# A two-layer graph network on one core: layer 0's scatter and basis products put into one block, h normalised in pieces, coefficients in one TensorE pass

## What was changed

h is made and stored in five pieces of two node tiles: statistics, square root, normalisation, ReLU and store of one piece follow each other, with other work between. ScalarE clears G in pieces between these steps, and the last part of G that the temporaries held is cleared by ScalarE and no longer by VectorE. The first eight gathers wait only for the stored h and the flag `wide`. The coefficients are made from fp32r operands: the one-hot columns are exact, `w_comp` is split in a high and a low part side by side, so that there is one product of 64 columns for four tiles; VectorE then copies the high half, adds the low half and multiplies by norm. The basis products stand in the same block as the scatter and are unrolled; the first two basis pieces are loaded when `coef`, whose memory they take, is free of its first 128 tiles, and the first is split when TensorE has done the last scatter product. The bias is added on GpSimd after the eighth piece. At the turn from the first half of the nodes to the second, VectorE makes one piece of the next half before it takes the five banks out.

```diff
     def gathers(eng, rows_free, per_tile):
         for t in range(T):
             q = t % ROWS
-            eng.wait_ge(rows_free, (t + 1) * per_tile)
+            wait(eng, rows_free, (t - ROWS + 1) * per_tile)
             eng.indirect_dma_start(rows[:, q, :], None, h0_rows,
...
         @block.sync
             eng.wait_ge(h_out, stored)
+            eng.wait_ge(coef_free, 1)
+            for g in range(ROUNDS * pieces):
+                b, c = divmod(g % pieces, KC)
+                wait(eng, lo_at, 2 * (g - 1))
+                eng.dma_start(wb[:, g % 2, :], bases[b, c * P:(c + 1) * P, :]).then_inc(wb_in[g % 2], 16)
...
         @block.gpsimd
-            eng.wait_ge(type_at, 3)
...
+            eng.wait_ge(norm_at, 3 * NT // 2)
+            eng.memset(flat[:, A_CUT:A_CUT + 3250], 0.0).then_inc(g_zero, 1)
+            eng.memset(flat[:, A_CUT + 3250:TEMP_AT], 0.0).then_inc(g_zero, 1)
...
+            eng.wait_ge(bias_in, 32)
+            eng.wait_ge(used, 8)
+            for t in range(NT):
+                eng.tensor_tensor(x1[:, t, :], x1[:, t, :], bias[:, :], ALU.add).then_inc(biased, 1)
...
         @block.scalar
+            for i in range(NT // 2):
+                own = slice(2 * i, 2 * i + 2)
+                eng.wait_ge(stat, 4 * i + 4)
+                eng.activation(std[:, own], mv[:, own, 1:2].squeeze(2), ACT.Sqrt, bias=eps)\
+                    .then_inc(std_at, 1)
+                z += STEP
+                clear(z, min(z + STEP, A_CUT))
+                for t in (2 * i, 2 * i + 1):
+                    eng.wait_ge(norm_at, 3 * i + 2 + t % 2)
+                    eng.activation(h0[:, t, :], h0[:, t, :], ACT.Relu).then_inc(h_at, 1)
...
+            eng.wait_ge(l0_mm, 1)
+            for g in range(ROUNDS * pieces):
+                s = g % 2
+                wait(eng, used, g - 1)
+                eng.wait_ge(wb_in[s], 16 * (g // 2 + 1))
+                eng.activation(wb_hi[:, s, :], wb[:, s, :], ACT.Copy).then_inc(hi_at, 1)
+                if g == 0:
+                    eng.wait_ge(g_done, 1)
+                eng.activation(g_hi[:, s, :], g_part(*divmod(g, pieces)), ACT.Copy).then_inc(hi_at, 1)
...
         @block.tensor
-                    mm = eng.matmul(coef_ps[:, 2 * c + h, first:first + width],
-                                    hot[:, n % 4, j * P:(j + 1) * P], wc[:, 0:width], start=True,
-                                    stop=True)
+                    eng.matmul(coef_part(n * QT + j), hot[:, n % 4, j * P:(j + 1) * P],
+                               wc_hl[:, :, :].rearrange("p h c -> p (h c)"), start=True, stop=True)\
+                        .then_inc(coef_mm, 1)
...
         @block.vector
+            def coefs(k):
...
+                eng.tensor_copy(own.rearrange("p (g q) b -> p g (q b)", q=QT), part[:, :, 0, :])\
+                    .then_inc(coef_at, 1)
...
+                eng.tensor_tensor(own.rearrange("p (g q) b -> p g (q b)", q=QT),
+                                  own.rearrange("p (g q) b -> p g (q b)", q=QT), part[:, :, 1, :],
+                                  ALU.add).then_inc(coef_at, 1)
...
+                eng.tensor_tensor(own, own, norm_sb[:, g0 * QT:g1 * QT].unsqueeze(2)
+                                  .to_broadcast([P, n * QT, NB]), ALU.mult).then_inc(coef_at, 1)
...
+            for i in range(2, NT // 2):
+                statistics(i)
+                eng.wait_ge(base_done, 6)
+                type_rows(i - 2)
+                normalise(i)
...
+            for n in range(EARLY + 3, HOTS):
                 type_rows(n)
+                if n % 2 == 0:
+                    coefs((n - EARLY - 3) // 2)
+            eng.wait_ge(coef_at, 3)
+            for k in range(ROWS):
+                build_s(eng, k, k, dst_rel[:, k:k + 1]).then_inc(s_at, 1)
+            for k in range((HOTS - EARLY - 2) // 2, COEFS):
+                coefs(k)
...
-            eng.memset(flat[:, TEMP_AT:ET_AT], 0.0).then_inc(g_zero, 1)
...
+            for r in range(ROUNDS):
+                for g in range(r * pieces + 2 * (r > 0), (r + 1) * pieces):
+                    low_parts(g)
+                if r + 1 < ROUNDS:
+                    low_parts((r + 1) * pieces)
+                eng.wait_ge(used, (r + 1) * pieces)
+                eng.wait_ge(biased, NT)
+                for k in range(TR):
+                    own = x1[:, r * TR + k, :]
+                    eng.tensor_tensor(own, own, b_ps[0:NP, k, :], ALU.add).then_inc(got, 1)
+                if r + 1 < ROUNDS:
+                    low_parts((r + 1) * pieces + 1)
```

More of the change, by code:

```diff
@@ L58 @@
 ET_AT = H0_AT - TQ * P
-TEMP_AT = ET_AT - P - 4 * 512 - 1024
+TEMP_AT = ET_AT - P - 2 * R - 4 * 512 - 1024
 def wait(eng, sem, value):
@@ L115, in gnn_kernel @@
             small = sbuf(st, "small", [P, 1024])
-            hot = sbuf(st, "hot", [P, 4, 512])
+            hot = sbuf(st, "hot", [P, 4, 512], F32R)
+            wc_hl = sbuf(st, "wc_hl", [P, 2, QT * NB], F32R)
             sel_r = sbuf(st, "sel_r", [QT, P], F32R)
@@ L121, in gnn_kernel @@
             h0 = sbuf(st, "h0", [NP, NT, D])
-            first_parts = (small, hot, sel_r, et, et_r, h0)
+            first_parts = (small, hot, wc_hl, sel_r, et, et_r, h0)
         with ExitStack() as st:
@@ L125, in gnn_kernel @@
             with ExitStack() as st2:
[L126 to L131, removed]
+                layer0_stages(nc, st2, sbuf, psum, sem, G, first_parts, x1, src_idx, dst_idx, dst_row,
+                              dst_rel, win_node, coef, iota, ident, wide, src_t, dst_t, norm_t, etype,
+                              w_comp, x_v, h0_v, h0_rows, bases, h_bias)
         layer0.close()
@@ L155, in gnn_kernel, with layer0_stages @@
                          beta, out_v)
[L158 to L165, removed]
+def layer0_stages(nc, st, sbuf, psum, sem, G, first_parts, x1, src_idx, dst_idx, dst_row, dst_rel,
+                  win_node, coef, iota, ident, wide, src_t, dst_t, norm_t, etype, w_comp, x_v, h0_v,
+                  h0_rows, bases, h_bias):
+    ROUNDS = 2
+    TR = NT // ROUNDS
+    W = TR * NP
+    pieces = NB * KC
+    with ExitStack() as scatter:
+        rows = sbuf(scatter, "rows", [P, ROWS, D])
+        S = sbuf(scatter, "S", [P, ROWS, NB, WN])
+        zero = sbuf(scatter, "zero", [P, 1])
+        node = sbuf(scatter, "l0_node", [P, 1])
+    wb = coef[:, :, :].rearrange("p t b -> p (t b)")[:, 0:2 * D].rearrange("p (s n) -> p s n", s=2)
+    wb_hi = sbuf(st, "wb_hi", [P, 2, D], F32R)
+    wb_lo = sbuf(st, "wb_lo", [P, 2, D], F32R)
+    g_hi = sbuf(st, "g_hi", [P, 2, W], F32R)
+    g_lo = sbuf(st, "g_lo", [P, 2, W], F32R)
+    bias = sbuf(st, "bias0", [NP, D])
+    small, hot, wc_hl, sel_r, et, et_r, h0 = first_parts
     flat = G[:, :, :, :].rearrange("p c b n -> p (c b n)")
     HOTS = -(-TQ // QT)
-    TYPE_BANKS = 3
-    EARLY = 5
+    TYPE_BANKS = 2
+    PART = QT * NB
+    COEFS = -(-TQ // 8)
+    EARLY = 3
     def temp(at, n, parts=P):
@@ L205, in scatter_layer0 @@
     type_ps = ps[:, 1:1 + TYPE_BANKS, :]
-    coef_ps = ps[:, 4:8, :]
+    b_ps = ps[:, 0:TR, :]
     idx_in = sem(st, "idx_in")
@@ L239, in scatter_layer0, with coef_part, g_part @@
     zero_at = sem(st, "zero_at")
+    wc_at = sem(st, "wc_at")
     g_zero = sem(st, "g_zero")
-    A_CUT = 15000
-    stored = 32 * (NT // 2)
+    l0_mm = sem(st, "l0_mm")
+    g_done = sem(st, "g_done")
+    coef_free = sem(st, "coef_free")
+    bias_in = sem(st, "bias0_in")
+    biased = sem(st, "biased")
+    wb_in = [sem(st, f"wb_in{i}") for i in range(2)]
+    hi_at = sem(st, "bases_hi_at")
+    lo_at = sem(st, "bases_lo_at")
+    used = sem(st, "wb_used")
+    got = sem(st, "got")
+    A_CUT = TEMP_AT - 6500
+    STEP = 2048
+    ZEROS = 3 + NT // 2 + 1 + 3 + 2
+    stored = 32 * (NT // 2)
+    def coef_part(g):
+        at = (3 + g // 8) * 512 + g % 8 * 2 * PART if g < 40 else 384 + (g - 40) * 2 * PART
+        return ps[:, at // 512, at % 512:at % 512 + 2 * PART]
+    def g_part(r, m):
+        b, c = divmod(m, KC)
+        return G[:, c, b, r * W:(r + 1) * W]
     def cols_of(n):
@@ L289, in _ @@
             eng.wait_ge(h_out, stored)
+            eng.wait_ge(coef_free, 1)
[3 more added lines that the diff above has]
+                eng.dma_start(wb[:, g % 2, :], bases[b, c * P:(c + 1) * P, :]).then_inc(wb_in[g % 2], 16)
+                if g == 1:
+                    eng.wait_ge(l0_mm, 1)
+                    for own in NP_CUTS:
+                        eng.dma_start(bias[own, :], h_bias.partition_broadcast(own.stop - own.start))\
+                            .then_inc(bias_in, 16)
         @block.gpsimd
@@ L308, in _ @@
                               pattern=[[-1, P]], channel_multiplier=R).then_inc(made, 1)
-            eng.wait_ge(type_at, 3)
-            step = -(-(TEMP_AT - A_CUT) // 4)
-            for z in range(A_CUT, TEMP_AT, step):
-                eng.memset(flat[:, z:min(z + step, TEMP_AT)], 0.0).then_inc(g_zero, 1)
+            eng.wait_ge(norm_at, 3 * NT // 2)
```

(175 more changed lines are left out.)

88 lines of the change are left out of this document (removed).

## The program it belongs to

```python
h = jnp.maximum(_layernorm(x, axis=-1), 0.0)
weight = jnp.einsum('rb,bio->rio', w_comp, bases)
h_rel = jnp.einsum('ni,rio->rno', h, weight)
msg = h_rel[etype, src] * norm
out = jax.ops.segment_sum(msg, dst, num_segments=n_nodes) + h_bias
x = x + out
# then layer 1: a normalised h, an edge MLP (two layers with mish), a segment sum and a node MLP
```

## Where the time went without the edit

| what | us |
| --- | --- |
| time, median of three runs (lowest to highest) | 1540.61 (1539.81 to 1542.25) |
| the profiled execution's own time | 1539.24 |
| its span in the profile | 1537.5 |
| TensorE (PE) busy with products | 1385.0 |
| VectorE (DVE) busy | 1006.8 |
| ScalarE (ACT) busy | 869.6 |
| GpSimd (POOL) busy | 501.6 |

### Profiler output for the unedited kernel

One profiled execution on the slowest core, in us unless ns is written; L12 is line 12 of the kernel. 1 busy time (PEld: TensorE's weight loads), 2 busy tenths in 40 slices (PEclk: granted clock), 3 DMA queues, 4 the chain that ended last, 5 costly groups with the idle time before them and its releaser, 6 DMA issues. The chain is left out here.

```text
span 1537.5 us, 24128 instructions
## 1 busy us (share of the span) xinstructions
PE 1385.0 (90%) x7450; PEld 1159.6 (75%) x7450; DVE 1006.8 (65%) x1840; ACT 869.6 (57%) x764; POOL 501.6 (33%) x519
## 2 busy tenths in 40 slices
PE   6788887899899694899999999999999999995994
PEld 4677776677677472688888888888888888884773
DVE  6677776544444662577777777777777777752346
ACT  5100000333333232598888888888888888883551
POOL 3677775400000103333333333333333333201520
PEclk9999999999999796899999999999999999996997
DMA  6577776222222445333333333333323332203002
GB/s 143 156 204 206 206 206 175 77 75 77 65 76 69 131 125 147 99 95 97 95 85 87 90 91 87 87 97 96 89 86 86 89 93 85 62 1 111 0 0 67
DMA packets 65607, 154.35 MB, mean 100 GB/s; under 512 B 12874, under 2 KB 13426, under 8 KB 65562
## 3 DMA queue, kind: packets, MB, share of 16 engines
q0 software_dynamic: 26880, 88.10, 20.1%
q1 hardware_dynamic: 37586, 64.50, 14.8%
q10 hardware_dynamic: 1096, 1.20, 0.3%
HBM read 140.89 MB, written 12.87 MB: 100 GB/s over the span
## 5 line engine op out<-in xcount | busy, mean ns | idle before, releaser
L1273 POOL DMA_INDIRECT X<-xa_rows,src_idx x168 | 162.3, 966 | 542.9 <-DVE U L1154 413.2
L993 PE MATMUL pz<-w_hi,h_hi 128*128 128x512 f32 x672 | 272.8, 406 | 0.0
L993 PE MATMUL pz<-w_hi,h_lo 128*128 128x512 f32 x672 | 263.9, 393 | 0.0
L993 PE MATMUL pz<-w_lo,h_hi 128*128 128x512 f32 x672 | 262.9, 391 | 0.0
L602 ACT ACTIVATE g_hi<-G 128x625 fp32r x64 | 46.6, 727 | 371.1 <-PEq L609 220.8
L258 PE MATMUL l_ps<-S,rows 128*128 128x128 f32 x1344 | 189.3, 286 | 32.2 <-DMA rows<-h_rows,src_idx 14.9
L258 PEld LDWEIGHTS l_ps<-S,rows 128*128 128x128 f32 x1344 | 164.6, 193 | 57.0 <-issue 38.2
L1154 DVE TENSOR_TENSOR U<-U,X 128x2048 f32<-128x2048 f32 x84 | 191.9, 2285 | 6.6 <-ACT U L1082 6.2
L252 POOL DMA_INDIRECT rows<-h_rows,src_idx x168 | 165.1, 983 | 73.5 <-PE l_ps L258 28.9
L1000 PEld LDWEIGHTS pg<-one,U 128*128 128x128 f32 x1344 | 173.4, 197 | 16.4 <-DVE U L1154 6.1
L1000 PE MATMUL pg<-one,U 128*128 128x16 f32 x1344 | 164.0, 260 | 5.9 <-DVE U L1154 5.9
(11 more groups left out here) (163 smaller groups left out, 2344.4 us busy)
## 6 DMA issues: line engine op xcount, KB each, us to landing
coef<-in_bases SPq DMA_DIRECT2D x64, 256.0 KB, 2.6
ea<-in_edge_attr SPq DMA_DIRECT2D x84, 128.0 KB, 2.6
wx<-xb_parts SPq DMA_DIRECT2D x168, 64.0 KB, 1.8
xb_parts<-parts_b SPq DMA_DIRECT2D x10, 448.0 KB
rows<-h_rows,src_idx POOLq DMA_INDIRECT x168, 3.7
dst_b<-in_dst_e SPq DMA_DIRECT2D x42, 64.0 KB, 2.3
X<-xa_rows,src_idx POOLq DMA_INDIRECT x168, 3.7
x<-in_x SPq DMA_DIRECT2D x5, 448.0 KB
```

The lines of the kernel that those rows point to most:

```text
L993: mm = eng.matmul(pz2[:, k % 2, :], part[:, k % 2, c * P:(c + 1) * P], w[:, c, :], start=(n == 0), stop=(n == 3 * KC - 1))
L1273: eng.indirect_dma_start(X[:, s, k * D:(k + 1) * D], None, xa_rows, bass.IndirectOffsetOnAxis(ap=src_idx[:, t:t + 1], axis=0))\
```

## Measured

The edit saved 1.1% of the run time.

The changed kernel takes 1524.73 us (median of four runs, 1521.35 to 1526.87) against 1540.21 for the kernel before in the same session: a ratio of 0.9893, 95% interval 0.9880 to 0.9906, so about 15.5 us less. The profiled execution took 1523.84 us, its span is 1522.1 us; that of before was 1537.5, so the two traces differ by 15.4 us, and they can be compared stretch by stretch.

What follows compares the result with a forecast made beforehand. GpSimd was taken to pace layer 0's scatter, about 1.26 us a tile, with TensorE waits at the handover and in the basis products; 9 + 6 + 1 + 3 - 1.5 is about 17.5 us saved, hence 1523 us, range 1514 to 1531.

Steps and rivals of the forecast that it cites:

- The scatter ends 9 us earlier: Layer 0, scatter into G: with earlier gathers and the ring at the same pace, it ends about 9 us earlier.
- The first product: Layer 0, start of the scatter: the first scatter product was put at about 46 us, against 47.6 before.
- The ninth gather: Layer 0, scatter: needing then only the first scatter product, it was put at about 47.5 us, against 56.3 before.
- The cause of it: Layer 0, before the scatter: without credit the first eight gathers run while coefficients are made; VectorE's added passes offset its lost clear.
- The three passes: Layer 0, coefficients: VectorE gains three passes, estimated 3 to 4 us more, and loses a clear of similar size.
- Handover 6 us: Layer 0, last addition into G to first basis product: basis already loaded and split, about 2 us for 8.2, 6 saved.
- A little over 1 us from a shorter slow stretch: Layer 0, handover: shorter idle should spare a little over 1 us in which products ran at twice the usual pitch.
- Turn of the halves, 3 us: Layer 0, basis products: of some 4.7 us TensorE waited there, preparing a piece ahead should save about 3.
- Bias additions cost 1.5 us: Layer 0, basis products: bias additions now slow VectorE beside running products, a loss of perhaps 1.5 us.

## Looking back

### Why the prediction was right, and where its steps missed

Forecast was 1523 us (1514 to 1531); measured 1524.7. The direction, the range and the three places were right; the sum hides misses of both signs, and that they nearly cancel is luck.

The main cause of the gain is that three waits of TensorE or GpSimd in layer 0's chain are shorter: the scatter into G ends 5.6 us earlier, the handover from it to the basis products is 6.0 us shorter, and the basis products take 4.1 us less, by a shorter stop at the turn from the first half of the nodes to the second. Each was traced to its part of the change: with the first gather made to wait for the coefficients again, the last scatter addition ended at 265.1 us, as before, in place of 259.4, and the kernel took 1530.3 us; with the first bases loaded only after the last scatter addition, the handover took 5.75 us in place of 2.28; with the old order at the turn of the halves TensorE stood still 4.5 us in place of 0.9 and the kernel took 1528.4 us.

*The scatter ends 9 us earlier: mis-sized, 5.6.* The first product was put at 46 and came at 46.9. The ninth gather was put at 47.5 and left at 49.2, because it needs the end of the first tile's products, 2.3 us after their start. Then the tenth and the eleventh waited for TensorE too (0.75 us idle in place of 0.30), and some of the lead was lost again. The 5.6 is a figure of two traces: another kernel with the same program up to there ended its scatter 1.6 us earlier than the changed one.

*The cause of it was put in the first eight gathers, which no longer wait for TensorE's credit, with VectorE's three passes over the coefficients set against the clear of G that it loses: half of it failed.* The three passes cost VectorE 5.0 us (6.9 in place of 1.9), where 3 to 4 were put, and the coefficients did end later (45.9 us, before 43.0). But the clear was priced as VectorE's time only. It also held GpSimd: in the kernel before, a gather took 3.4 us instead of 0.96 while VectorE cleared G. Taking away the credit alone in the kernel before brought 2.5 us; that and the move of the clear to ScalarE brought 8.1 us and a last addition at 259.2, which is 5.8 us earlier than in the kernel before. So storing h in pieces and the single-pass coefficients, which stand first in the change, were not needed for the earlier scatter. What they cost or give in other surroundings was not tried.

*Handover 6 us: right, 5.96.* Of it 3.5 is the early load, 2.5 the joined block and its order.

*A little over 1 us from a shorter slow stretch: wrong sign.* The stop ahead of the first basis product was shorter, 3.1 us for 9.1, but 14 products then followed at the slow pitch of 0.43 us where before there were 7. By the starts of the products that is about 2.9 us lost (6.14 us for 14 pitches that take 0.232 each at full clock) in place of 1.5. The count is in part chance: in another kernel with the same stop it was 9.

*Turn of the halves, 3 us: mis-sized, 5.2.* The stop fell from 4.7 to 0.9 us as foreseen, but the 8 slow products behind it, which had cost 1.6 us, went as well. Of these 5.4 us a short wait some fifteen products later took 0.2 back.

*Bias additions cost 1.5 us: did not come.* They stretched VectorE's low parts of G from 0.81 to 1.90 us from 293 to 310 us, but with one piece of the basis prepared ahead TensorE waited only 0.4 us in that stretch; before, a wait beside such additions at the stage's start had cost it 0.8. What the prediction did not see is that in the kernel before these additions ran from 270.0 us, beside the low part of the basis that the first product waited for:

```profile
271.36 1.70 DVE L638 TENSOR_TENSOR wb_lo<-coef,wb_hi 128x512 fp32r<-128x512 f32 x1 [3.11 <-ACT wb_hi L604]
```

In the changed kernel, with no addition beside it, this takes 0.69 us. The rows stand side by side; no run parts the two.

The terms as measured, 5.6 + 6.0 - 1.4 + 5.2 + 0.4, give 15.8 us; up to the last basis product the two traces differ by 15.6.

### What to carry to other kernels

Before a wait is taken away, ask what will set the next step then: here the ninth gather followed from the pace of the first eight before, and from the end of TensorE's first tile after, so that GpSimd stood idle for 3.6 us of its early start. An operation that is moved between engines should be priced on every engine that it holds up, not on its own alone; a row whose duration is three times that of its equals is the place to look. And a stop of TensorE cost twice here, its own length and the slow products behind it: the stop cut from 9.1 to 3.1 us kept its slow products, and the one cut from 4.7 to 0.9 us lost them.

### What the runs showed of the hardware

**Some instructions of VectorE and GpSimd stood still for each other.** In the kernel that loads the bases only after the last scatter addition, a preparation of VectorE (128x168; the next operation of the same size takes 0.33 us) met both of GpSimd's clears; in the changed kernel it met one. Timeline of the former, then of the changed kernel:

```profile
26.57 2.81 POOL L356 MEMSET G<- 128x3250 f32 x1 [23.95 <-DVE h L512]
...
27.32 4.89 DVE L576 TENSOR_SCALAR small<-dst_rel 128x168 f32<-128x168 f32 x1
...
29.31 2.81 POOL L357 MEMSET G<- 128x3250 f32 x1
```

```profile
26.63 2.81 POOL L355 MEMSET G<- 128x3250 f32 x1 [24.00 <-DVE h L511]
...
27.39 2.15 DVE L575 TENSOR_SCALAR small<-dst_rel 128x168 f32<-128x168 f32 x1
...
29.37 2.91 POOL L356 MEMSET G<- 128x3250 f32 x1
```

It ended 0.09 us after the second clear in the one (32.21 and 32.12) and 0.10 us after the first in the other (29.54 and 29.44). The two programs are the same up to there, so nothing in the edit decides which of the two happens. It shifts the prologue, the work ahead of the first scatter product, by 2.7 us: the first gather left at 38.2 in place of 35.5. The same operation took 1.36 us in the kernel before, and 3.86 and 3.85 in two kernels made from it, one whose first gathers do not wait for TensorE's credit and one with the clear moved to ScalarE as well. For this reason their coefficients ended 2.1 and 2.4 us later than in the kernel before.

The Trainium skill (SBUF — State Buffer, Who interferes with whom) says that the port pair these two engines share is an exclusive lock, and that the one that issues first holds it for its whole instruction while the other blocks fully. The trace agrees that the other stands still to the end, with these ends. Of the order it shows less: the preparation's row begins 2.0 us ahead of the second clear's (27.32 and 29.31), and yet it ended behind that clear; and in the former of these two a gather's row begins 0.3 us ahead of VectorE's clear (46.44 and 46.73), and yet it ended 0.97 us behind it. When each asked for the ports, no row tells. The same section of the Trainium skill says that a VectorE instruction with at most one input in SBUF, outside the two-port modes, does not contend with GpSimd. VectorE's clear has no input, yet a gather beside it took 3.40 and 3.99 us for 0.96 in the two kernels that have it, and with the clear on ScalarE (48.45 to 51.30 us) two gathers beside it took 0.96. In which mode the clear ran, no run tells, so here the measurement decides. Not every pair is held: VectorE's additions into G took 0.69 us beside gathers of 0.96.

**How long TensorE stays slow does not follow the length of the stop.** Counted are the products behind a stop until one is followed by the next within 0.30 us; in the changed kernel the clock granted in that stretch (262 to 268 us) was 0.52, and 1.00 behind it. At the start of the basis products a stop of 3.1 us was followed by 14 such products in the changed kernel, by 14 with the old order at the turn and by 9 with the wait of the first gather put back, three programs that are the same there; 6.6 us (bases loaded late) by 7; 9.1 us (the kernel before) by 7; 7.8 us (the kernel before without the credit) by 13; 9.2 us (with the clear moved as well) by 9. At the turn of the halves, one and the same stop of 4.7 us was followed by 8 in the kernel before, by 11 without credit and by 9 with the clear moved too; 4.5 us (old order put back) by 13; the 0.9 us of the changed kernel by none. The Trainium skill (TensorE: Matmul & The Clock Gate, What's actually happening) says that the number of slow products varies from run to run of one kernel; the spread from 9 to 14 at one code and one stop agrees, as far as single traces of three kernels can show it. At 0.2 us a product the spread from 7 to 14 is 1.4 us of difference between executions, by estimate.
